# Whole-array loads for four of sixteen channel groups in the forward transform over h

## The chip, the cores and the metric

One Trainium2 chip, one program on all 8 of its cores. The time is the device time in microseconds (us) of the slowest core. Each core has TensorE (PE, with its weight loads shown as PEld), VectorE (DVE), ScalarE (ACT), GpSimd (POOL), SyncE (SP, which issues transfers) and 16 DMA engines. No core exchanges data with another.

## The reference, cut to what matters

The input x has shape (64, 64, 64, 32): depth d, height h, width w, channels c. Four layers follow each other, each of the form x + conv(groupnorm(x)):

```python
X = jnp.fft.rfftn(x, s=(127, 127, 127), axes=(0, 1, 2), norm='ortho')   # layer 0: 3-D spectrum
oc1 = jnp.einsum('dhwi,iodhw->dhwo', X[:16, :16, :16, :], w1s)           # and three more corners
y = jnp.fft.irfftn(out_ft, s=(127, 127, 127), axes=(0, 1, 2), norm='ortho')[:d, :h, :w, :]
```

Layer 1 is a spline per channel, layer 2 a 3 by 3 convolution of signs, layer 3 a 2-D spectral mix. The change touches only the first step of layer 0: the transform over h of the raw x, of which 17 frequencies are kept.

## The kernel before, in words

All arithmetic of the transforms is fp32 on TensorE, and the trace shows each fp32 matmul as two passes, each with its own weight load. There are three stages.

**Forward stage** (`phase_forward`, names beginning with A_). Every core transforms the whole x. It goes through x in 32 pairs of depths, `n` = 0 to 31 (in the loops `s`). A pair is a tile of 128 partitions (2 depths of 64 rows h) with 64 x 32 elements (w, c). For each pair:

- SP loads the pair (1 MB) into one of six buffers `X`; the load for pair s + 6 is issued once POOL, ACT and DVE have read pair s (`used`). Quarters of the first weight tiles of the next stage (`load_piece`) are put in between.
- POOL reorders it in three copies (line 379), and ACT the last four channels (`order_last`, line 317), from w-then-c into channel order, in `XN` (the trace calls it L_once), double-buffered. In `XN` the 64 columns of channel 2g are followed by those of channel 2g + 1.
- DVE takes statistics of the raw pair (`statistics`, line 391, eight instructions).
- TensorE does `over_h` (line 470): for each of 16 groups `g` (two channels) it multiplies the group's columns, as weights, by the table `fh` of 68 columns. There are three PSUM banks, `BANKS`: groups 0 to 5, 6 to 10 and 11 to 15. ACT copies each bank to `rows`.
- TensorE does `over_w` (line 481) on the rows of the pair before: 4 matmuls of 272 columns, on the two column tiles of 64. ACT copies one result to `turn`, and DVE adds and subtracts (`spectra`, line 401) into the spectrum `L_modes`.
- At eight places (`MEAN_AT`, `VAR_AT` and the end) TensorE also does `means` (line 492) or `spreads` (lines 499 and 500), with weights of 128 columns.

TensorE's order in the forward stage is written out by hand: `over_h(s, 0)`, then (if due) means or spreads, `over_w(s - 1)`, `over_h(s, 1)`, `over_h(s, 2)`. Once all pairs are done, 32 chunks are transposed on TensorE (`turn_chunk`, line 510) and put back by ACT and DVE (`put_back`).

**Depth stage** (`phase_depth`, names B_). POOL and DVE normalise the spectrum, TensorE transforms over depth (line 754), multiplies by the layer's weights (`products`, line 780, 64 tiles of 2 MB, the first seven of which are loaded during or behind the forward stage) and transforms back (line 794). SP issues the load of tile 7 after the first product, and each later one when a product has freed its buffer.

**Image stage** (`phase_images`, names C_). The rest, on the core's own eight depths. Two of its lines are used below: 1746, a matmul on two column tiles of 64, and right behind it and without a wait 1748, a matmul with weights of 128 columns and 16 moving columns.

Of the kernel before, what the change touches and what calls it, by code (L numbers as in the profile page):

```python
# [232 lines left out]
def phase_forward(nc, x, consts, l0):  # L233
# [5 lines left out]
    with ExitStack() as ctx:  # L239
# [5 lines left out]
        XN = [ordered[:, half * ROW:(half + 1) * ROW].rearrange("p (c w) -> p c w", c=C) for half in range(2)]  # L245
        rows = [pl.sb(f"rows{p}", [128, G, 2, KHP * PAIR]) for p in range(2)]
        turn = [pl.sb(f"turn{p}", [128, 8 * KHP * PAIR]) for p in range(2)]
        fh = pl.sb("fh", [128, 2 * PAIR * KHP])
        fw = pl.sb("fw", [128, 2, 64])
        ident = pl.sb("ident", [128, 128])  # L250
        P_h = [pl.ps(f"ph{b}") for b in range(3)]
# [12 lines left out]
        MEAN_AT = {st.BATCH * q + 9: q for q in range(3)}  # L264
        VAR_AT = {st.BATCH * q + 11: q for q in range(3)}
        OURS = 14
        FULL = 8 * KHP * PAIR
        CHUNKS = 2 * M
        RING = [*P_h, *P_z[0], *P_z[1]]
# [10 lines left out]
        @block.sync  # L280
        def _(sp):
            def load(s):
                sp.dma_start(X[s % BUFS], xv[s]).then_inc(x_in[s % BUFS], 16)

            def used(n):
                sp.wait_ge(s_order, len(BANKS) * (n + 1))
                sp.wait_ge(s_order_act, n + 1)
                sp.wait_ge(st.s_bn, n + 1)

            load(0)  # L290
            sp.dma_start(fh[:], consts["fh0"]).then_inc(s_const, 16)
            load(1)
            sp.dma_start(fw[:], consts["fw0"]).then_inc(s_const, 16)
            load(2)
            for dst, name in ((st.avg, "avg0"), (st.mine, "mine0"), (ident, "ident")):
                sp.dma_start(dst[:], consts[name]).then_inc(s_stat_in, 16)
            for s in range(3, BUFS):
                load(s)
            for dst, name in ((l0.fd, "fd0"), (l0.ed, "ed0"), (l0.diag, "diag8"), (l0.box, "box0")):
                sp.dma_start(dst[:], consts[name]).then_inc(l0.tables_in, 16)  # L300
            for s in range(NP - BUFS):
                used(s)
                load(s + BUFS)
                if s in PIECE_AT:
                    l0.load_piece(sp, *PIECE_AT[s])
            for half, n in ((l0.EARLY, NP - 5), (l0.EARLY + 1, NP - 3), (l0.RING, NP - 1), (l0.RING + 1, None)):
                if n is not None:
                    used(n)
                else:
                    sp.wait_ge(s_h, len(BANKS) * NP)  # L310
                for piece in range(l0.PIECES):
                    l0.load_piece(sp, half, piece)

        @block.scalar
        def _(act):
            def copy(dst, src):
                return act.activation(dst, src, ACT.Copy)  # L317
# [10 lines left out]
            def keep_turned(n):  # L328

                act.wait_ge(s_w, n + 1)  # L330
                if n >= 2:
                    act.wait_ge(s_z, 2 * (n - 1))
                copy(turn[n % 2][:, :], P_z[n % 2][1][:, 0:FULL]).then_inc(s_turn, 1)

            def order_last(n):

                act.wait_ge(x_in[n % BUFS], 16 * (n // BUFS + 1))
                if n >= 2:
                    act.wait_ge(s_h, len(BANKS) * (n - 1))
                copy(XN[n % 2][:, 2 * OURS:].rearrange("p c w -> p w c"),  # L340
                     X[n % BUFS].rearrange("p (w c) -> p w c", c=C)[:, :, 2 * OURS:]).then_inc(s_order_act, 1)

# [26 lines left out]
        def _(pool):  # L369
            pool.memset(warm[:], 1.0).then_inc(s_warm, 1)  # L370
            pool.memset(st.mhalf[:], -0.5).then_inc(st.s_mh, 1)
            for n in range(NP):
                pool.wait_ge(x_in[n % BUFS], 16 * (n // BUFS + 1))
                by_channel = X[n % BUFS].rearrange("p (w c) -> p c w", c=C)
                for b, (lo, hi) in enumerate(BANKS):
                    if n >= 2:
                        pool.wait_ge(s_h, len(BANKS) * (n - 2) + b + 1)
                    hi = min(hi, OURS)
                    pool.tensor_copy(XN[n % 2][:, 2 * lo:2 * hi], by_channel[:, 2 * lo:2 * hi]).then_inc(s_order, 1)  # L379
# [5 lines left out]
        def _(dve):  # L385
# [8 lines left out]
            def spectra(n):  # L394
# [3 lines left out]
                for sign, op in ((0, ALU.add), (1, ALU.subtract)):  # L398
                    straight, turned = [t[:, 0:FULL].rearrange("p (g h d) -> p g h d", g=8, d=PAIR)[:, :, sign:sign + M]
                                        for t in (P_z[n % 2][0], turn[n % 2])]  # L400
# [51 lines left out]
        @block.tensor  # L452
        def _(pe):
            def keep_warm(times):

                for n in range(times):
                    pe.matmul(P_z[1][1][:, :], warm[:, 0:128], warm[:, :], start=True, stop=True)

            def over_h(n, b):

                pe.wait_ge(s_order, len(BANKS) * n + b + 1)
                if b == len(BANKS) - 1:
                    pe.wait_ge(s_order_act, n + 1)
                if n >= 1:
                    pe.wait_ge(s_rows, len(BANKS) * (n - 1) + b + 1)
                lo, hi = BANKS[b]
                width = 2 * PAIR * KHP
                for g in range(lo, hi):
                    for c2 in range(2):
                        ins = pe.matmul(P_h[b][c2 * 64:c2 * 64 + 64, (g - lo) * width:(g - lo + 1) * width],  # L470
                                        XN[n % 2][:, 2 * g + c2], fh[:, :], start=True, stop=True, tile_position=(0, c2 * 64))
                ins.then_inc(s_h, 1)

            def over_w(n):

                pe.wait_ge(s_rows, len(BANKS) * (n + 1))
                if n >= 2:
                    pe.wait_ge(s_z, 2 * (n - 1))
                for ri in range(2):
                    for half in range(2):  # L480
                        ins = pe.matmul(P_z[n % 2][ri][half * 64:half * 64 + 64, 0:FULL], fw[:, ri],  # L481
                                        rows[n % 2][:, half * 8:half * 8 + 8, ri], start=True, stop=True,
                                        tile_position=(0, half * 64))
                ins.then_inc(s_w, 1)

            def means(q):

                pe.wait_ge(st.s_bn, st.BATCH * (q + 1))
                if q >= 1:
                    pe.wait_ge(st.s_own, 2 * q)  # L490
                    pe.wait_ge(st.s_dev, q)
                pe.matmul(st.p_mean, st.avg[:, :], st.batch(q).rearrange("p n a s -> p (n a) s")[:, :, 1::3],
                          start=True, stop=True).then_inc(st.s_pmean, 1)

            def spreads(q):

                pe.wait_ge(st.s_dev2, q + 1)
                pe.wait_ge(st.s_own, 2 * q + 1)
                pe.matmul(st.p_var, st.avg[:, :], st.dev2[:].rearrange("p n g -> p (n g)"), start=True, stop=False)
                pe.matmul(st.p_var, st.avg[:, :], st.batch(q).rearrange("p n a s -> p (n a) s")[:, :, 2::3],  # L500
                          start=False, stop=True).then_inc(st.s_pvar, 1)

            def turn_chunk(c):

                j, quad = divmod(c, 2)
                if c >= len(RING):
                    before = c - len(RING)
                    pe.wait_ge(s_back[("act", "dve")[before % 2]], before // 2 + 1)
                for g in range(4):
                    ins = pe.transpose(RING[c % len(RING)][:, g * 128:g * 128 + 128],  # L510
                                       by_pair[:, j, 4 * quad + g].rearrange("p s d -> p (s d)"), ident[:, :])
                ins.then_inc(s_t, 1)

            pe.wait_ge(s_warm, 1)
            keep_warm(39)
            pe.wait_ge(s_const, 32)
            for s in range(NP + 1):
                if s < NP:
                    over_h(s, 0)
                if s == 1:  # L520
                    pe.wait_ge(s_stat_in, 48)
                if s in MEAN_AT:
                    means(MEAN_AT[s])
                if s in VAR_AT:
                    spreads(VAR_AT[s])
                if s == NP:
                    means(3)
                if s >= 1:
                    over_w(s - 1)
                if s < NP:  # L530
                    over_h(s, 1)
                    over_h(s, 2)
            pe.wait_ge(s_z, 2 * NP)
            for c in range(CHUNKS):
                turn_chunk(c)
                if c == 1:
                    spreads(3)
# [1537 lines left out]
```

## Time and profile before

| | |
|---|---|
| time, median of 3 runs | 856.94 us (855.61 to 857.45) |
| the profiled execution, its own time | 859.96 us |
| its span, slowest core (core 6) | 858.2 us |
| spans of the eight cores | 845.8 to 858.2 us |
| busy in the span: PE, PEld, DVE, ACT, POOL | 74%, 49%, 63%, 33%, 33% |
| forward stage on core 6: first `over_h` to last `over_w` | 13.0 to 146.6 us |
| first load of the depth stage's own | 180.5 us |

The busy shares are averages over three stages with different limits. In rows, "x24" is the count of instructions, and "128*64 128x68" means weights of 128 rows by 64 columns and 68 moving columns. An idle time is followed by what ended it; "issue" is time in which the engine waited for nothing that the profile shows. A matmul's recorded duration includes its way through the array, so matmuls in a row overlap, and their pace is read from the length of a row of them: length less one duration, divided by the count less one.

### The profile page before, as it was taken

What the parts mean: (1) busy time and instruction counts of PE and PEld (TensorE: products, weight loads), DVE (VectorE), ACT (ScalarE), POOL (GpSimd) and SP (SyncE); (2) the same over time, 40 slices, a digit from 0 to 9 for tenths busy, and PEclk for the clock granted to TensorE, in tenths of its full rate; (3) what the DMA queues carried; (4) which work ended last, traced back from release to release, by engine and by line L of the source; (5) the groups of instructions that cost most, each with busy time, mean ns of one, the idle gap of its engine ahead of it and who ended that gap; (6) DMA issues with size and microseconds to landing.
All of it is one profiled execution on the core that took longest, in us unless ns stands there. A gap on an engine that the chain in (4) does not pass through costs nothing. (4 is left out here: it accounts for less than half of the span.)

```text
span 858.2 us, 20966 instructions; the slowest of 8 cores (845.8 to 858.2 us)
## 1 busy us (share of the span) xinstructions
PE 636.4 (74%) x8935; PEld 420.1 (49%) x8935; DVE 539.4 (63%) x1084; ACT 280.5 (33%) x467; POOL 279.5 (33%) x300
## 2 busy tenths in 40 slices
PE   8878788779556676657766655647899989999667
PEld 4666676746424343334434323335245443457566
DVE  2987777888725466566655486415888788744214
ACT  3555454421301110111111011003768666743111
POOL 5898884596999000000000000005322224110000
PEclk9999998879956776786677778757899999999788
DMA  8999998349999999999999999445493335543543
GB/s 262 324 338 338 334 310 299 98 171 324 299 326 340 337 339 340 347 339 331 342 341 344 336 337 338 173 126 169 113 228 101 104 79 144 153 126 91 110 148 150
DMA packets 47000, 211.31 MB, mean 246 GB/s; under 512 B 16488, under 2 KB 27080, under 8 KB 33468
## 3 DMA queue, kind: packets, MB, share of 16 engines
q1 hardware_dynamic: 39462, 199.83, 71.6%
q0 software_dynamic: 2528, 6.25, 2.7%
q10 hardware_dynamic: 4918, 3.89, 1.6%
q8 instruction: 71, 1.16, 0.5%
q14 instruction: 21, 0.17, 0.1%
HBM read 183.22 MB, written 9.44 MB: 225 GB/s over the span
## 5 line engine op out<-in xcount | busy, mean ns | idle before, releaser
L780 PE MATMUL B_pm<-L_w,B_sz 128*32 128x256 f32 x1984 | 169.3, 501 | 123.7 <-DMA L_w<-in_L_conv_w 120.6
L780 PEld LDWEIGHTS B_pm<-L_w,B_sz 128*32 128x32 f32 x1984 | 75.3, 136 | 199.9 <-issue 95.5
L699 DVE TENSOR_TENSOR B_cross<-B_pm,L_diag 128x1024 f32<-128x1024 f32 x63 | 77.2, 1225 | 127.0 <-PE B_pm L780 125.4
L666 ACT ACTIVATE B_sz<-B_pd 32x256 f32<-32x256 f32 x128 | 47.8, 374 | 223.0 <-PE B_pd L754 220.3
L582 POOL DMA_DIRECT2D K_im<-B_y x2 | 1.4, 683 | 281.1 <-ACT B_y L666 281.1
L470 PE MATMUL A_ph<-A_fh,L_once 128*64 128x68 f32 x2048 | 75.2, 230 | 20.7 <-issue 13.3
L470 PEld LDWEIGHTS A_ph<-A_fh,L_once 128*64 128x64 f32 x2048 | 72.7, 142 | 28.6 <-issue 15.2
L704 DVE TENSOR_REDUCE B_r<-B_cross 128x128 f32<-128x1024 f32 x63 | 76.9, 1220 | 2.2
L379 POOL COPY L_once<-L_w 128x768 f32<-128x768 f32 (+2 forms) x60 | 71.6, 1240 | 9.9 <-DMA L_w<-in_x 5.7
L1383 ACT ACTIVATE C_square<-C_wk,K_shut 128x2048 f32<-128x2048 f32 x32 | 63.2, 1995 | 7.5 <-DVE C_wk L1532 6.2
L754 PEld LDWEIGHTS B_pd<-L_fd,L_modes 64*128 64x128 f32 x512 | 57.5, 308 | 16.1 <-issue 16.1
L754 PE MATMUL B_pd<-L_fd,L_modes 64*128 64x128 f32 x512 | 60.6, 399 | 5.4 <-DVE L_modes L599 5.4
L1768 PE MATMUL C_pu<-C_square,K_cb 128*32 128x512 f32 x384 | 53.3, 626 | 12.2 <-DVE C_ub L1545 11.4
L734 DVE COPY B_sz<-B_pd 32x256 f32<-32x256 f32 x120 | 50.8, 423 | 17.7 <-PE B_pd L754 14.4
L317 ACT ACTIVATE A_rows<-A_ph 128x340 f32<-128x340 f32 (+1 forms) x96 | 44.6, 482 | 37.9 <-PE A_ph L470 37.3
L391 DVE BATCH_NORM_STATS2 A_bn<-L_w 128x6 f32<-128x256 f32 x160 | 54.0, 410 | 0.0
L1775 PE MATMUL C_pf<-C_square,K_ca 128*32 128x512 f32 x384 | 52.7, 617 | 0.0
L379 POOL COPY L_once<-L_once 128x768 f32<-128x768 f32 (+2 forms) x36 | 42.9, 1245 | 12.7 <-DMA L_once<-in_x 12.0
L666 ACT ACTIVATE B_y<-B_py 128x128 f32<-128x128 f32 x32 | 8.9, 277 | 114.2 <-PE B_py L794 113.9
L481 PE MATMUL A_pz<-A_rows,A_fw 128*64 128x272 f32 x256 | 40.8, 434 | 4.9 <-issue 3.8
L596 POOL TENSOR_TENSOR L_modes<-L_modes,B_part 128x256 f32<-128x256 f32 x60 | 43.3, 743 | 2.4
L1532 DVE TENSOR_SCALAR C_wk<-C_copies,K_low,K_high 128x2048 f32<-128x2048 f32 x32 | 43.9, 1401 | 0.0
(196 smaller groups left out, 968.1 us busy)
## 6 DMA issues: line engine op xcount, KB each, us to landing
L_w<-in_L_conv_w SPq DMA_DIRECT2D x56, 2048.0 KB, 27.5
L_w<-in_x SPq DMA_DIRECT2D x20, 1024.0 KB, 16.7
L_once<-in_x SPq DMA_DIRECT2D x12, 1024.0 KB, 14.4
L_w<-in_L_conv_w SPq DMA_DIRECT2D x20, 512.0 KB, 15.1
C_copies<-C_xt SPq DMA_DIRECT2D x40, 128.0 KB, 4.1
L_once<-in_L_conv_w SPq DMA_DIRECT2D x8, 512.0 KB, 9.5
C_four<-in_x_own SPq DMA_DIRECT2D x4, 1024.0 KB, 10.2
C_copies<-in_L_conv_W SPq DMA_DIRECT2D x2, 2048.0 KB, 9.2
```

The source lines that it names most:

```text
L379: pool.tensor_copy(XN[n % 2][:, 2 * lo:2 * hi], by_channel[:, 2 * lo:2 * hi]).then_inc(s_order, 1)
L391: ins = dve.bn_stats(st.bn[:, s, pair, :], by_group[:, :, pair])
L470: ins = pe.matmul(P_h[b][c2 * 64:c2 * 64 + 64, (g - lo) * width:(g - lo + 1) * width], XN[n % 2][:, 2 * g + c2], fh[:, :], start=True, sto ...
L666: return act.activation(dst, src, ACT.Copy)
L699: dve.tensor_tensor(cross[:], P_m[half][:, :].rearrange("p (n b) -> p n b", b=8), l0.diag[:].unsqueeze(1).broadcast_to([128, 128, 8]), ALU ...
L704: dve.tensor_reduce(R[t % 2][:, 2 * half:2 * half + 2].rearrange("p k s o -> p (k s o)"), cross[:], AX_X, ALU.add).then_inc(s_r, 1)
L734: operands(dve, lambda d, s: dve.tensor_copy(d, s), 1, t // 2 + 1)
L754: ins = pe.matmul(P_d[:, kg * 128:kg * 128 + 128], by_depth[rows, 4 * quad:4 * quad + 4, :, :, :, kw, ri] .rearrange("p j a c g -> p (j a ...
L780: ins = pe.matmul(P_m[half][kg * 32:kg * 32 + 32, at:at + 256], SZ[kw % 2][:, 2 * half + k2, hh * 4 + kg, 2 * s:2 * s + 2] .rearrange("p r ...
L1383: act.activation(QK[n % 4], WK[n % 3], ACT.Square, bias=shut[:, n % KG:n % KG + 1]).then_inc(s_q, 1)
L1768: ins = pe.matmul(PU[w4 * C:w4 * C + C, :], CB[:, g], QK[n % 4][:, w4 * 512:w4 * 512 + 512], start=(g == 0), stop=(g == KG - 1), tile_posi ...
L1775: ins = pe.matmul(PF[w4 * C:w4 * C + C, :], CA[:, g], QK[n % 4][:, w4 * 512:w4 * 512 + 512], start=(g == 0), stop=(g == KG - 1), tile_posi ...
```

## The change

In `over_h`, for groups 0, 5, 6 and 11 (`WHOLE`) of each pair, the two matmuls with weights of 64 columns, each on a column tile of its own, become one matmul whose weights are the 128 columns of both channels. Its output, 128 partitions by 68 columns of the same bank, lies where the two outputs lay. The other twelve groups stay as they were, and so do all waits and increments.

```diff
+        WHOLE = (0, 5, 6, 11)
...
                 for g in range(lo, hi):
+                    at = slice((g - lo) * width, (g - lo + 1) * width)
+                    if g in WHOLE:
+                        ins = pe.matmul(P_h[b][:, at], XN[n % 2][:, 2 * g:2 * g + 2].rearrange("p c w -> p (c w)"),
+                                        fh[:, :], start=True, stop=True)
+                        continue
                     for c2 in range(2):
-                        ins = pe.matmul(P_h[b][c2 * 64:c2 * 64 + 64, (g - lo) * width:(g - lo + 1) * width],
+                        ins = pe.matmul(P_h[b][c2 * 64:c2 * 64 + 64, at],
                                         XN[n % 2][:, 2 * g + c2], fh[:, :], start=True, stop=True, tile_position=(0, c2 * 64))
```

In TensorE's written order group 5 is the last before `over_w` (or means, or spreads), group 6 the first behind it, and groups 15 and 0 are neighbours from one pair to the next. So no two whole groups are neighbours.

## Rows read from the trace of the kernel before

**Rows 1.** Spans and granted clock by core.

```profile
core 4: 857.9 us, clock 0.857
core 6: 858.2 us, clock 0.837
```

**Rows 2.** Busy time by stretch: engines, then PEclk, DMA share, GB/s.

```profile
13.00:146.60 133.60, 109.54 (x2324) 92.28 (x2324) 108.08 (x329) 69.54 (x161) 110.46 (x93) 0.94 0.95 323
150.00:182.00 32.00, 23.47 (x202) 20.75 (x203) 26.55 (x39) 12.49 (x24) 21.43 (x18) 0.77 0.22 68
182.00:540.00 358.00, 235.99 (x2506) 142.18 (x2502) 217.41 (x335) 52.88 (x149) 85.39 (x107) 0.76 0.99 335
```

**Rows 3.** Groups by line, 13 to 147 us: busy, mean ns | idle before.

```profile
L391 DVE BATCH_NORM_STATS2 A_bn<-L_w 128x6 f32<-128x256 f32 x160 | 54.0, 410 | 0.0
L391 DVE BATCH_NORM_STATS2 A_bn<-L_once 128x6 f32<-128x256 f32 x96 | 32.3, 410 | 16.9 <-DMA A_ident<-table_ident 16.9
L401 DVE TENSOR_TENSOR L_modes<-A_pz,A_turn 128x256 f32<-128x256 f32 x62 | 23.2, 417 | 18.2 <-ACT A_turn L317 18.1
```

**Rows 4.** Who waited for whom, 13 to 147 us: total, times, longest.

```profile
PE A_ph L470 <- issue: 13.3, 10, 2.2
PE A_ph L470 <- POOL L_once L379: 5.8, 7, 2.2
PE A_pz L481 <- issue: 3.8, 2, 2.1
```

**Rows 5.** Timeline of PE: start, length, and what.

```profile
13.00 2.82 PE L470 MATMUL A_ph<-A_fh,L_once 128*64 128x68 f32 x88 [1.54 <-DMA A_fw<-table_fw]
...
92.06 1.14 PE L481 MATMUL A_pz<-A_rows,A_fw 128*64 128x272 f32 x8
```

**Rows 6.** Timeline of all engines, 56.5 to 58 us, a spreads.

```profile
56.56 0.52 PE L470 MATMUL A_ph<-A_fh,L_once 128*64 128x68 f32 x10 [1.02 <-issue]
...
57.01 0.30 PEld L499 LDWEIGHTS A_pstat<-A_dev,A_avg 128*128 128x128 f32 x2
57.01 0.49 PE L499 MATMUL A_pstat<-A_dev,A_avg 128*128 128x128 f32 x2
...
57.22 0.30 PEld L500 LDWEIGHTS A_pstat<-A_bn,A_avg 128*128 128x128 f32 x2
...
57.77 0.20 PEld L481 LDWEIGHTS A_pz<-A_rows,A_fw 128*64 128x64 f32 x4 [0.24 <-ACT A_rows L317]
```

**Rows 7.** Timeline of PE and PEld, 682 to 683.5 us.

```profile
682.06 1.08 PE L1746 MATMUL C_pb<-C_rows,K_fw 128*64 128x512 f32 x4
683.07 0.40 PE L1748 MATMUL C_pb<-C_own,K_dc 128*128 128x16 f32 x2
...
683.07 0.30 PEld L1748 LDWEIGHTS C_pb<-C_own,K_dc 128*128 128x128 f32 x2 [0.81 <-issue]
683.40 0.16 PEld L1768 LDWEIGHTS C_pu<-C_square,K_cb 128*32 128x32 f32 x8
```

**Rows 8.** One line's durations in ns, min/median/max, for four lines.

```profile
L470 PEld LDWEIGHTS A_ph<-A_fh,L_once x2048: 132/137/231, 13.0 to 143.7; 128*64 128x64 f32 x187
L470 PE MATMUL A_ph<-A_fh,L_once x2048: 219/223/321, 13.0 to 143.7; 128*64 128x68 f32 x187
...
L481 PE MATMUL A_pz<-A_rows,A_fw x256: 391/392/716, 16.9 to 145.9; 128*64 128x272 f32 x128
...
L1746 PE MATMUL C_pb<-C_rows,K_fw x32: 592/618/643, 680.7 to 793.9; 128*64 128x512 f32 x32
...
L1748 PEld LDWEIGHTS C_pb<-C_own,K_dc x16: 186/188/189, 681.7 to 794.6; 128*128 128x128 f32 x16
```

**Rows 9.** DMA, 13 to 147 us: the instructions' queue, and x loads to landing.

```profile
q8 instruction: 18, 0.29, 0.9%
...
L_w<-in_x SPq DMA_DIRECT2D x16, 1024.0 KB, 17.3
```

**Rows 10.** Timeline of PE, 68.5 to 72 us.

```profile
69.01 0.52 PE L470 MATMUL A_ph<-A_fh,L_once 128*64 128x68 f32 x11
71.56 0.63 PE L470 MATMUL A_ph<-A_fh,L_once 128*64 128x68 f32 x14 [2.04 <-issue]
```

**Rows 11.** Groups by line, 182 to 540 us.

```profile
L780 PE MATMUL B_pm<-L_w,B_sz 128*32 128x256 f32 x1856 | 157.7, 499 | 115.4 <-DMA L_w<-in_L_conv_w 115.4
...
L754 PE MATMUL B_pd<-L_fd,L_modes 64*128 64x128 f32 x470 | 55.4, 396 | 0.0
```

**Rows 12.** Timeline around the first load of the depth stage.

```profile
180.47 0.33 SPq L222 DMA_DIRECT2D L_w<-in_L_conv_w  x1
```

**Rows 13.** Busy time by stretch, two stretches behind long pauses of PE.

```profile
71.60:77.00 5.40, 5.40 (x104) 4.92 (x106) 2.71 (x9) 2.74 (x6) 5.09 (x5) 0.68 1.01 341
102.70:107.00 4.30, 4.30 (x71) 4.12 (x72) 3.28 (x10) 2.19 (x5) 2.83 (x4) 0.60 0.96 328
```

## The prediction

> **What bounds the kernel now.** I began with the spans by core: cores 4 and 6 end last, so a change of time has to show there [rows 1]. The busy time by stretch then gives the three stages different limits [rows 2]. From 182 to 540 us the DMA share is 0.99 and TensorE's only idle time is 115.4 us for weight tiles [rows 11]: that stretch lasts as long as its transfers do, and it starts when the first product is done, because SP issues its first load then, at 180.47 us [rows 12]. Between 150 and 182 us the DMA share is 0.22: the seven tiles loaded ahead are there, nothing of the later stream is under way, and a chain of transposes, statistics and normalisation runs behind the last `over_w` at 146.6 us. So a delay of the end of the forward stage goes into the total at its full size, and a gain too. No slack lies behind it.
>
> The forward stage, 133.6 us long, is the place to look. None of its resources is full: DMA share 0.95, POOL 110.5 us busy, DVE 108.1 us [rows 2]. Per pair of depths DVE needs 8 x 0.41 + 2 x 0.417 = 4.1 us, 131 us for 32 pairs [rows 3], and its idle 18.1 us are waits for ACT's `turn`, that is, for TensorE's `over_w`. TensorE's own work I count from the pace of its passes. 88 passes over h take 2.82 us with the last one 0.22 us long, so one pass every 2.60 / 87 = 0.030 us; 8 passes over w take 1.14 us with the last 0.39, so 0.75 us for three steps of two passes; 0.05 of it is a first load that nothing hides (below), which leaves 0.23 a step [rows 5, 8]. A pair of depths has 64 and 8 passes: 64 x 0.030 + 4 x 0.23 = 2.83 us, 90.6 us for 32. A spreads takes 57.77 - 57.01 + 0.09 = 0.85 us [rows 6] and a means, with half of its passes, about 0.6; four means and three spreads fall inside the loop, 5 us. TensorE could do the stage in 96 us; it is stretched to 133.6 by waits, among them 17.1 us of "issue" pauses and 5.8 us for POOL [rows 4]. So TensorE has at most 38 us to give away, and part of these are pauses that are its own.
>
> **What a whole group costs.** Removed per whole group: four passes of 0.030 = 0.12 us. Both channels' passes run side by side on their column tiles, so the two tiles together already use the array's full width. Added: two passes with loads of 128 columns. What such a pass costs between neighbours on column tiles, three rows show.
>
> The switch in. In a run over h a load starts about one step of 0.06 us after the last pass of its tile. Ahead of a spreads the last pass over h starts at 56.56 + 0.52 - 0.22 = 56.86 and the first load of 128 columns at 57.01, that is 0.15 later [rows 6]. The same surplus stands where no wait is involved: the last pass of line 1746 starts at 682.06 + 1.08 - 0.59 = 682.55, its 512 columns take 512 x 0.03 x 2 / 68 = 0.45 us at the pace over h (by 229 ns for 272 columns 0.43), and line 1748's load starts at 683.07, 0.52 after it [rows 7, 8]. So a switch of form costs about 0.09 us in which nothing streams.
>
> The whole passes and the switch out. From line 1748's first load at 683.07 to the next load on column tiles at 683.40 are 0.33 us, for two loads of 128 columns, two times 16 moving columns and the second switch [rows 7]. The two loads start 0.30 - 0.19 = 0.11 us apart [rows 7, 8], longer than the 0.06 us for which 68 columns stream: the load sets the pace now, and only the last pass's columns are exposed. For 68 columns instead of 16 that adds 52 x 0.06 / 68 = 0.045 us, so 0.37 us. Then the first load of 64 columns behind the switch is not hidden either: four such loads take 0.20 us where one is recorded at 0.14, so the second pair of them starts some 0.05 us after the first [rows 6, 8].
>
> Sum: 0.09 + 0.37 + 0.05 = 0.51 us instead of 0.12, so +0.39 us for each whole group. No two of them are neighbours, so all four pay in full: 1.57 us per pair of depths, 128 x 0.39 = 50 us in the stage. Where means or spreads stand behind group 5, seven times, one switch and one exposed load fall away: about -1 us.
>
> At this place the Trainium skill has a rule that would give another sum. "TensorE: Matmul & The Clock Gate", Part 3, "What overlaps and what doesn't", states that a weight load overlaps matmuls in flight only if their row groups differ. All loads here take all four row groups, so by it no load would overlap, and a whole group would take 0.09 + 0.11 + 0.06 + 0.11 + 0.06 + 0.09 + 0.05 = 0.57 us and the stage 7 us more than my sum. The trace speaks against it: in the spreads two loads of 128 columns start 0.11 us apart while the first pass streams its 128 columns [rows 6], and the pace of 0.06 us for two passes side by side leaves no room for a load in turn [rows 5].
>
> Another of its rules, "TensorEngine Tiling (Array Packing)", "Key Properties", says that changing the tiling mode, not only the tile, drains TensorE. The switches above agree, with 0.09 us each; by that rule the change buys eight drains per pair, and without it the sum would be 23 us lower (256 x 0.09).
>
> **What that does to the stage.** TensorE's work per pair goes from 2.83 to 2.83 + 1.57 = 4.4 us. That is more than DVE's 4.1 us and more than POOL's 110.5 / 31 = 3.6 us, so TensorE becomes the bound. Its 38 us of slack can't absorb all of it. The new end of the last `over_w`: start 13.0, plus 32 x 4.4 = 140.6, plus means and spreads 4: 157.6 us, against 146.6. That is +11 us with no pause at all. POOL may run two pairs ahead and the x loads six, so waits on them should vanish: an x load takes some 17 us from issue to landing [rows 9], four pairs. ACT's copies lie beside TensorE's longer banks.
>
> What remains are the "issue" pauses. They come with the instruction queue: 18 packets of 16 KB in the stage [rows 9], and a typical one has TensorE stop in mid-bank for 2.04 us with no wait of its own [rows 10]. I take them as TensorE running out of instructions. The change issues 8 passes fewer per pair, 256 in all, and as many loads: 512 of 2 x (2,048 + 256) = 4,608 instructions, so 16 packets instead of 18. How long a pause is depends on how fast TensorE uses up its reserve. Before, it did 72 passes in 2.83 us, 25 per us, and paused up to 2.2 us. In the depth stage it does 2,506 passes in 358 - 115 us, 10 per us, at the same DMA load, and has no such pause at all on either of its lines [rows 2, 11]. After the change it does 64 passes in 4.4 us, 14.5 per us, nearer to 10 than to 25. The bounds are 0 and 17.1 us; I take 4 us, some 0.25 us for each packet. The clock fell to 0.68 and 0.60 in the stretches right behind pauses of over 2 us [rows 13]; without such pauses I expect it to stay at the full level, so I add nothing for it.
>
> End of the stage: 157.6 + 4 = 161.6, +15 us. The chain behind it and the later stages move by as much. The profiled execution's 859.96 us become 875; it lies 3.0 above the median of 856.94, so the median becomes 872.0 us, 1.7% more. The likeliest case alone has a range of 866 to 879 (no pause at all to twice my pauses and a few us of other waits).
>
> **The rivals.**
>
> *Cheap switches, partly hidden (13%).* If a switch costs much less when no wait or increment stands beside it, a whole group costs about half the surplus, 0.2 us. TensorE then needs 3.6 us per pair, below DVE's 4.1, and the surplus of 25 us goes largely into its slack: +2 to +8 us, 859 to 865. For it: only one line shows the switch in without a wait. Against: that line shows the same 0.09.
>
> *Hidden altogether (6%).* The same with a surplus under 0.1 us: DVE and DMA keep setting the stage's pace, within 0.2% of before (855.2 to 858.7). Within 0.2% is about what a measurement of this kernel can't tell from no change. Nothing in the rows speaks for so small a surplus.
>
> *Faster (7%).* Fewer instructions mean two refills less, 2 x 2 us, and shorter pauses elsewhere: 852 to 855. This decides if a whole group costs under 0.12 + 0.03 us (4 us / 128 groups); the nearest row, line 1748 with its 0.33 us for 16 columns, lies far above.
>
> *The pauses stay (14%).* If TensorE's reserve is fixed in time and not in instructions, 16 pauses of up to 2 us each and slow clock behind them, as now, come on top of 157.6: another 17 to 25 us. The median would be 882 to 893.
>
> *Loads do not overlap (5%).* The rule of Part 3 above, as a mechanism of this kernel: 128 x 0.06 = +7 us on my forecast, 879.
>
> *The clock falls (5%).* With eight gaps per pair TensorE streams for a smaller share of the time. With a third of TensorE's 141 us at the 0.6 seen behind pauses [rows 13], 47 us become 78, and the forecast 903; a sixth gives 888. Against it: the pauses that came ahead of those stretches should shrink.
>
> The likeliest case holds 50%. Range 860 to 888: it leaves out faster, most of hidden, and the top of the last cases. Faster 0.07, within 0.2% 0.06, slower 0.87.
>
> **What would show it.** Loads of 128 columns of the h line about 0.11 us apart, 0.15 us behind the last pass on tiles; a group of them 0.5 us in all; the last `over_w` near 161 us; idle time of TensorE on POOL almost gone, and waits of POOL, ACT and DVE for TensorE grown; "issue" pauses well under 17 us; the depth stretch as long as before. I am wrong if the last `over_w` ends below 152 us (switches cheaper), if the pauses stay (then near 175), or if the stretch from 182 us on shrinks by what the forward stage loses.

## The result and the profile after

The changed kernel takes 870.51 us (median of 4 runs, 867.18 to 890.20); before takes 857.20. The ratio is 1.0132, with a 95% interval of 1.0092 to 1.0171: 1.3% slower. One of the four runs, that of 890.20 us, is left out of the ratio, as a whole die showed a lower clock in it, and the median of the other three is 869.50. Forecast were 872.0 us and 860 to 888.

The profiled execution took 869.50 us, against 859.96 before. Its spans by core, then busy time by stretch (columns as in [rows 2]), core 0:

```profile
core 0: 867.7 us, clock 0.870
core 6: 864.5 us, clock 0.868
```

```profile
13.00:158.00 145.00, 144.66 (x2068) 108.63 (x2067) 109.44 (x329) 75.18 (x162) 111.29 (x93) 1.00 0.92 297
```

Beside [rows 2]: TensorE is busy for 144.66 of 145 us, its clock is at the full level throughout on this core (0.94 before, on core 6), and the transfers have room now, 0.92 at 297 GB/s against 0.95 at 323. VectorE and GpSimd have the same work in a longer stretch. TensorE has become the bound. The timeline of PE and PEld of one pair of depths:

```profile
91.73 0.69 PE L476 MATMUL A_ph<-A_fh,L_once 128*64 128x68 f32 x15
92.34 0.44 PE L472 MATMUL A_ph<-A_fh,L_once 128*128 128x68 f32 x2
92.71 0.69 PE L476 MATMUL A_ph<-A_fh,L_once 128*64 128x68 f32 x16
93.34 0.44 PE L472 MATMUL A_ph<-A_fh,L_once 128*128 128x68 f32 x2
93.71 1.14 PE L487 MATMUL A_pz<-A_rows,A_fw 128*64 128x272 f32 x8
94.77 0.44 PE L472 MATMUL A_ph<-A_fh,L_once 128*128 128x68 f32 x2
95.14 0.69 PE L476 MATMUL A_ph<-A_fh,L_once 128*64 128x68 f32 x16
95.77 0.44 PE L472 MATMUL A_ph<-A_fh,L_once 128*128 128x68 f32 x2
96.13 0.69 PE L476 MATMUL A_ph<-A_fh,L_once 128*64 128x68 f32 x16
```

```profile
92.34 0.30 PEld L472 LDWEIGHTS A_ph<-A_fh,L_once 128*128 128x128 f32 x2
92.71 0.55 PEld L476 LDWEIGHTS A_ph<-A_fh,L_once 128*64 128x64 f32 x16
93.34 0.30 PEld L472 LDWEIGHTS A_ph<-A_fh,L_once 128*128 128x128 f32 x2
```

Every pair repeats this. The run of passes on column tiles at 92.71 comes back at 97.12 (96.13 and one step of 0.99), so the period is 4.41 us; the prediction had 4.40. Behind a run the last pass starts at 92.71 + 0.69 - 0.22 = 93.18 and the wide load at 93.34: 0.16 us later, as in [rows 6]. From the first wide load to the next narrow one are 0.37 us (92.34 to 92.71).

The waits, 13 to 160 us, core 0:

```profile
DVE L_modes L402 <- ACT A_turn L318: 31.0, 29, 1.7
...
POOL L_once L380 <- PE A_ph L476: 14.6, 25, 1.1
PEld A_ph L472 <- issue: 12.8, 31, 0.4
POOL L_once L380 <- PE A_ph L472: 7.8, 24, 0.6
```

Of the "issue" pauses of PE in [rows 4] none is left. The 12.8 us on the load side are 31 gaps of 0.4 us, one per pair: the transform over w has its loads behind it, and the wide load of group 6 comes only once the 272 columns have streamed and the form has changed. VectorE's wait through ACT has grown from 18.2 to 31.0 us, GpSimd waits for TensorE instead of the reverse. The instruction queue, and the first load of the depth stage, answering to [rows 9] and [rows 12]:

```profile
q8 instruction: 16, 0.26, 0.8%
```

```profile
189.31 0.33 SPq L222 DMA_DIRECT2D L_w<-in_L_conv_w  x1
```

Over all eight cores, the last `over_w` ended at 142.5 to 147.8 us before and ends at 156.3 to 160.7 now. The mean stage, from the first matmul over h to the last over w, was 133.4 us and is 145.1: +11.7 us, where the total has +11.3 (857.20 x 0.0132). The first load of the depth stage moved from between 174.9 and 180.5 to between 188.8 and 192.9 us.

### The profile page after: what moved, and what is told of

It is laid out like the page before. It is cut to its first block and busy times, and to the rows that moved or that the text cites. A ratio compares the mean times of both kernels' runs of the same rounds, so it can differ in the third digit from the quotient of the medians.

```text
span 867.7 us, 20454 instructions; the slowest of 8 cores (855.9 to 867.7 us)
## 1 busy us (share of the span) xinstructions
PE 673.3 (78%) x8679; PEld 435.0 (50%) x8679; DVE 541.0 (62%) x1084; ACT 285.9 (33%) x467; POOL 280.2 (32%) x300
## 5 line engine op out<-in xcount | busy, mean ns | idle before, releaser
L786 PE MATMUL B_pm<-L_w,B_sz 128*32 128x256 f32 x1984 | 171.7, 507 | 122.1 <-DMA L_w<-in_L_conv_w 119.0
L476 PE MATMUL A_ph<-A_fh,L_once 128*64 128x68 f32 x1536 | 66.7, 229 | 0.0
L760 PEld LDWEIGHTS B_pd<-L_fd,L_modes 64*128 64x128 f32 x512 | 57.4, 308 | 16.4 <-issue 16.4
L1774 PE MATMUL C_pu<-C_square,K_cb 128*32 128x512 f32 x384 | 55.6, 650 | 12.3 <-DVE C_ub L1551 11.5
L740 DVE COPY B_sz<-B_pd 32x256 f32<-32x256 f32 x120 | 50.7, 423 | 18.1 <-PE B_pd L760 14.8
L476 PEld LDWEIGHTS A_ph<-A_fh,L_once 128*64 128x64 f32 x1536 | 53.1, 136 | 6.8
L472 PE MATMUL A_ph<-A_fh,L_once 128*128 128x68 f32 x256 | 56.1, 301 | 0.3 <-DMA A_fw<-table_fw 0.3
L472 PEld LDWEIGHTS A_ph<-A_fh,L_once 128*128 128x128 f32 x256 | 38.1, 188 | 20.5 <-issue 12.8
## 6 DMA issues: line engine op xcount, KB each, us to landing
L_once<-in_x SPq DMA_DIRECT2D x12, 1024.0 KB, 10.3
```

Of the source, the lines that this page charges most:

```text
L472: ins = pe.matmul(P_h[b][:, at], XN[n % 2][:, 2 * g:2 * g + 2].rearrange("p c w -> p (c w)"), fh[:, :], start=True, stop=True)
L476: ins = pe.matmul(P_h[b][c2 * 64:c2 * 64 + 64, at], XN[n % 2][:, 2 * g + c2], fh[:, :], start=True, stop=True, tile_position=(0, c2 * 64))
L760: ins = pe.matmul(P_d[:, kg * 128:kg * 128 + 128], by_depth[rows, 4 * quad:4 * quad + 4, :, :, :, kw, ri] .rearrange("p j a c g -> p (j a ...
L786: ins = pe.matmul(P_m[half][kg * 32:kg * 32 + 32, at:at + 256], SZ[kw % 2][:, 2 * half + k2, hh * 4 + kg, 2 * s:2 * s + 2] .rearrange("p r ...
L1774: ins = pe.matmul(PU[w4 * C:w4 * C + C, :], CB[:, g], QK[n % 4][:, w4 * 512:w4 * 512 + 512], start=(g == 0), stop=(g == KG - 1), tile_posi ...
```

## The experiments

Unless said otherwise the edits are of `WHOLE` in the changed kernel. Ratios are to the kernel before, with 95% intervals.

**Four whole groups as neighbours.**

```diff
-        WHOLE = (0, 5, 6, 11)
+        WHOLE = (6, 7, 8, 9)
```

> Four whole groups as in the change, but neighbours: 6, 7, 8 and 9. Theory A (the price is made of switches of form, 0.09 us each way with a first load that nothing hides, and of loads of 128 columns that set a pace of 0.107 us): one switch in and one out per pair of depths, 0.09 + 8 x 0.107 + 0.06 + 0.09 + 0.05 = 1.15 us where 0.48 stood, so TensorE needs 2.83 + 0.67 = 3.5 us per pair, less than VectorE's 4.1. The stage is no longer TensorE's, and the time is within 3 us of before (ratio 0.997 to 1.004). Theory B (each whole group costs its 0.39 us wherever it stands, because the wide load or the wide pass is what is slow): 4.4 us per pair, and the time is that of the change, ratio 1.013.

Measured: 849.47 us, ratio 0.9907 (0.9879 to 0.9936). Theory B is refuted, and neither theory had it faster. Theory A's price is right, its time is not. PE's timeline and the stretch, core 6:

```profile
92.30 1.64 PE L476 MATMUL A_ph<-A_fh,L_once 128*64 128x68 f32 x48
93.79 1.14 PE L487 MATMUL A_pz<-A_rows,A_fw 128*64 128x272 f32 x8
94.86 1.11 PE L472 MATMUL A_ph<-A_fh,L_once 128*128 128x68 f32 x8
95.89 1.10 PE L476 MATMUL A_ph<-A_fh,L_once 128*64 128x68 f32 x29
```

```profile
13.00:138.00 125.00, 121.22 (x2060) 97.23 (x2054) 109.01 (x330) 75.97 (x163) 110.54 (x93) 1.00 1.00 335
```

From the first wide load to the next narrow one are 95.89 - 94.86 = 1.03 us; with the switch in (0.09) and the unhidden load (0.05) the four groups cost 1.17 us, 0.29 each instead of 0.51. A pair takes TensorE 1.49 + 1.07 + 1.03 = 3.6 us. The last `over_w` ends at 136.6 to 139.5 us, 8 us earlier than before, although TensorE has 3.6 - 2.83 = 0.8 us more to do per pair. The DMA share is 1.00 and the clock full: the "issue" pauses went here too (two are left on this core, 1.3 us, and none over 0.45 us on the others).

**All sixteen groups whole.** `WHOLE = tuple(range(16))`.

> All sixteen groups whole: only two switches per pair of depths are left, around the transform over w. Theory A: 32 passes at 0.107 us are 3.42 us, plus 0.06 for the last pass's columns, two switches of 0.09 and one load of 0.05 and one of 0.107 less the pace already counted, 3.7 us; with 0.92 us over w TensorE needs 4.63 us per pair, the last transform over w ends near 13 + 148 + 3 = 164 us, and the time is 17 to 19 us over before (ratio 1.020 to 1.022). Theory B (0.39 us for each whole group, now sixteen): 2.83 + 6.3 = 9.1 us per pair, over 150 us more, ratio 1.18. Theory C (only the switches cost, a wide load nothing): 3.1 us per pair, no slower than before.

Measured: 908.45 us, ratio 1.0569 (1.0503 to 1.0634), outside every expectation. On seven of the eight profiled cores the stage takes 156.8 us, and their spans are 857.7 to 876.9 us. There theory A's count holds roughly, with the size off: PE and PEld of core 0,

```profile
91.76 3.51 PE L472 MATMUL A_ph<-A_fh,L_once 128*128 128x68 f32 x30
```

```profile
91.81 3.32 PEld L472 LDWEIGHTS A_ph<-A_fh,L_once 128*128 128x128 f32 x29
```

a wide load in a long run comes every (3.32 - 0.19) / 28 = 0.112 us, not 0.107, and a pair takes 4.78 us. Theories B and C fall. The last `over_w` ends at 168.6 to 170.1 us on these seven, where theory A had 164. The eighth core, core 7, decides the time:

```profile
13.00:60.00 47.00, 46.21 (x216) 39.38 (x217) 19.02 (x57) 12.65 (x27) 22.76 (x19) 0.54 0.78 259
60.00:120.00 60.00, 60.00 (x285) 50.95 (x284) 24.02 (x73) 15.92 (x35) 24.89 (x21) 0.54 0.37 132
120.00:218.00 98.00, 96.80 (x802) 82.77 (x802) 67.10 (x202) 46.99 (x102) 64.39 (x54) 1.00 0.65 238
```

```profile
13.79 7.28 PE L472 MATMUL A_ph<-A_fh,L_once 128*128 128x68 f32 x44 [1.49 <-DMA A_fw<-table_fw]
```

Its granted clock is at the lower of the two levels (1.2 GHz) from 16.4 to 115.4 us, and its stage takes 203.2 us. It had no pause right ahead of the fall: behind a wait of 1.49 us for a table its matmuls of whole groups ran without interruption from 13.8 us on. Neither was there a pause ahead of the rise. That wait is the longest of the eight cores' (the others 0.74 us at most), and in the changed kernel too the one core whose clock fell at the start, core 6, had the longest, 1.42 us. But before, cores waited up to 1.89 us there, and their clock fell at 22.8 us at the earliest. So what lowers the clock here, and what holds it for 99 us, is open: the other seven cores ran the same instructions at the full level. In each of the four runs one to two cores, not always the same, end over 890 us with a lower mean clock than most others. What is shown is that the clock can stay low while TensorE is issued wide loads and short streams back to back.

**Two isolated whole groups.** `WHOLE = (0, 6)`.

> Only two isolated whole groups, 0 and 6. Theory A prices them at 0.39 us each: TensorE needs 2.83 + 0.79 = 3.6 us per pair, below VectorE's 4.1, so the surplus is absorbed and the time is within 3 us of before (ratio 0.997 to 1.004). A theory in which each whole group adds its 0.39 us to the stage, whether or not TensorE is its bound, gives half of the change's surplus, +5.6 us, ratio 1.0065. The pauses of TensorE in mid-bank (30 us in all before, none after the change) should be shorter than before, if they depend on how fast it uses up its instructions: 64 + 4 passes in 3.6 us are 19 per us, between 25 and 14.5.

Measured: 853.47 us, ratio 0.9957 (0.9933 to 0.9981). Slightly faster, so theory A's bounds are missed by a little, and the proportional theory (1.0065) is refuted. "Issue" pauses over 0.45 us add up to 5.8 us per core, against 22.9 before. The expectations, here and below, count more widely: every interval of over 0.6 us from one start of a matmul to the next, whatever ended it. That count is 29.6 us before, 10.3 here and 0 with the change.

**An extra matmul without tile position.** In the kernel before:

```diff
+        AGAIN = (0, 5, 6, 11)
...
+                    if g in AGAIN:
+                        ins = pe.matmul(P_h[b][0:64, (g - lo) * width:(g - lo + 1) * width],
+                                        XN[n % 2][:, 2 * g], fh[:, :], start=True, stop=True)
```

> All groups on column tiles as before; behind groups 0, 5, 6 and 11 channel 2g is computed once more, same weights of 64 columns and same result, but without a tile position. If what costs is the switch of the array's form (theory A), each extra matmul costs two switches of 0.09, its own two passes of 0.06 and two unhidden loads of 0.055, about 0.4 us: TensorE at 4.4 us per pair, ratio near 1.013 as in the change although no load is wider than 64 columns. If the form follows from the 64 columns and not from the tile position, or if only the 128-column load costs, the extra matmul costs 0.12 us: 3.3 us per pair and no change of time (ratio 0.997 to 1.004).

Measured: 864.80 us, ratio 1.0097 (1.0068 to 1.0126). The time is between the two branches and nearer to the first (1.013); the timeline of PEld says that the mechanism is the second's, whose "no change of time" is missed:

```profile
91.74 0.14 PEld L471 LDWEIGHTS A_ph<-A_fh,L_once 128*64 128x64 f32 x2
91.80 0.20 PEld L474 LDWEIGHTS A_ph<-A_fh,L_once 128*64 128x64 f32 x2
91.86 0.73 PEld L471 LDWEIGHTS A_ph<-A_fh,L_once 128*64 128x64 f32 x20
```

Line 474, the extra matmul, is entered and left at the usual step of 0.06 us: no switch. This load of 64 columns behaves as on the column tile, although no position is named. So the extra work is 4 x 0.12 us per pair, 15 us in all, and the stage grew by 9.1 us (133.4 to 142.6). Of the rest, the pauses gave 2.7 us (22.9 to 20.2), and 5.3 us less at the lower clock (14.0 to 8.7) about as much again: hardly anything was absorbed. TensorE's slack before was smaller than I had it, since its pauses stayed.

These four left a new question: what are the pauses, and why do whole groups end them?

**Longer passes, no whole group.** In the kernel before, with the table filled by two loads instead of one:

```diff
-        fh = pl.sb("fh", [128, 2 * PAIR * KHP])
+        LONG = 96
+        fh = pl.sb("fh", [128, LONG])
...
-            sp.dma_start(fh[:], consts["fh0"]).then_inc(s_const, 16)
+            sp.dma_start(fh[:, 0:68], consts["fh0"]).then_inc(s_const, 16)
+            sp.dma_start(fh[:, 68:LONG], consts["fh0"][:, 0:LONG - 68]).then_inc(s_const, 16)
...
-                        ins = pe.matmul(P_h[b][c2 * 64:c2 * 64 + 64, (g - lo) * width:(g - lo + 1) * width],
+                        ins = pe.matmul(P_h[b][c2 * 64:c2 * 64 + 64, (g - lo) * width:(g - lo) * width + LONG],
...
-            pe.wait_ge(s_const, 32)
+            pe.wait_ge(s_const, 48)
```

> Every pass over h stays on its column tile, but streams 96 columns of the table instead of 68 (the 28 further ones are a repetition; the next group writes over them). No whole group, no switch, no fewer instructions; only the pace is slower: two passes side by side take 96 x 0.06 / 68 = 0.084 us, TensorE works 32 x 0.084 + 0.92 = 3.6 us per pair, 72 passes, 20 per us, where before it was 25. Theory P (the pauses in mid-bank come from TensorE using up its instructions faster than they are brought, so a slower pace shortens them): pauses of about 12 us in the stage, as with two isolated whole groups (19 per us, 9 to 13 us), and a time of 850 to 857 us, ratio 0.993 to 1.000, although 24 us of work were added. Rival Q (the pauses were shortened by the whole groups' drains or by their fewer instructions, not by the pace): pauses stay at 30 us, the stage grows by some 15 us beyond before, ratio 1.015.

Measured: 858.13 us, ratio 1.0013 (0.9982 to 1.0043). PE's waits, 13 to 147 us, core 7:

```profile
PEld A_ph L472 <- issue: 11.8, 9, 2.6
PE A_ph L472 <- issue: 10.4, 8, 2.4
```

24 us of work were added by the pace, and the stage grew by 2.0 us; the pauses fell from 22.9 to 9.7 us per core (29.6 to 13.1 by the count of the expectations, which had 12), and time at the lower clock from 14.0 to 2.1 us. Q is refuted; P's pauses come out, its time is at the edge.

**Two together.** `WHOLE = (7, 8)`.

> Whole groups 7 and 8 only, as neighbours: 0.09 + 4 x 0.107 + 0.06 + 0.09 + 0.05 = 0.72 us where 0.24 stood. TensorE works 3.3 us per pair, 68 passes, 20.5 per us. Theory P: pauses of 10 to 15 us instead of 30; work 106 + 5 and pauses 12 end the stage near 13 + 123 + some waits = 138 to 142 us, ratio 0.992 to 0.997. If the pauses went only because of the four whole groups, they stay at 25 us or more here and the time is that of before or above.

Measured: 851.00 us, ratio 0.9926 (0.9886 to 0.9967); last `over_w` at 138.1 to 141.8 us, pauses 7.1 us (11.4 by the count of the expectations). Both are as theory P had them.

**Three apart.** `WHOLE = (0, 6, 11)`.

> Whole groups 0, 6 and 11, all isolated, at 0.39 us each: TensorE works 2.83 + 1.18 = 4.0 us per pair, 66 passes, 16.5 per us. Work 128 + 5 us and pauses of 0 to 3 us end the stage at 146 to 149 us, where it ended before (142 to 148 on the eight cores): ratio 0.998 to 1.004. Were it the count of switches as such, and not TensorE's sum of work and pauses, that decides, this kernel would lie between two apart (0.9957) and the change (1.0132) by the line, at 1.004 to 1.006.

Measured: 857.89 us, ratio 1.0000 (0.9969 to 1.0031). Three isolated groups cost nothing and the fourth 1.3%: a line through the count of switches is refuted. The stage took 134.5 to 137.0 us on six cores and ended at 146.5 to 150.2, about where it was forecast; it took 141.4 and 141.8 on the two that were at the lower clock for 6.8 us.

**Six together.** `WHOLE = (6, 7, 8, 9, 10, 11)`.

> Whole groups 6 to 11 as neighbours: 0.09 + 12 x 0.107 + 0.06 + 0.09 + 0.05 = 1.57 us where 0.71 stood, TensorE works 3.7 us per pair, 60 passes, 16 per us. Work 118 + 5 and no pause end at 136 us if TensorE decides. With four together the last transform over w ended at 137 to 139 us with a DMA share of 1.00; so if the transfers decide there, this kernel ends at the same 137 to 139 us and has the same ratio of 0.989 to 0.993. If TensorE's pauses and work decided there, it would be 3 us slower than four together for its 6 us more of work, less the 4 us of pauses left.

Measured: 849.37 us, ratio 0.9896 (0.9820 to 0.9972), no slower than four together. The last `over_w` ends at 139.6 to 141.2 us, though, not at 137 to 139, and the stage is longer, 127.8 against 125.2 us, with TensorE busy all of it:

```profile
13.00:140.00 127.00, 126.77 (x1940) 103.65 (x1934) 108.98 (x329) 75.32 (x161) 109.93 (x93) 1.00 0.99 335
```

So TensorE and the transfers are level there, and the bound I gave to the transfers alone is not quite right. The total, the time of the slowest core, does not show the 2.6 us; its interval is wide enough to hold them, and the mean over the cores, in the table below, has 1.3 of them.

**The pauses, side by side.** Means over the eight cores of the profiled executions, worked out from their traces: passes per us, from the passes of a pair and the most common period from one `over_w` to the next; "issue" pauses of PE over 0.45 us; time at the lower clock; and length of the stage. The last column is the change of the eight cores' mean span against before, over the executions that the ratios rest on; that of the change is taken against the same executions of before as four together.

| kernel | passes per us | pauses, us | lower clock, us | stage, us | ratio | mean span, us |
|---|---|---|---|---|---|---|
| before | 72 / 2.87 = 25.1 | 22.9 | 14.0 | 133.4 | 1 | |
| extra matmul | 80 / 3.28 = 24.4 | 20.2 | 8.7 | 142.6 | 1.0097 | +7.9 |
| longer passes | 72 / 3.56 = 20.2 | 9.7 | 2.1 | 135.4 | 1.0013 | +0.4 |
| two together | 68 / 3.38 = 20.1 | 7.1 | 1.7 | 127.8 | 0.9926 | -7.9 |
| two apart | 68 / 3.61 = 18.8 | 5.8 | 3.4 | 133.2 | 0.9957 | -0.8 |
| four together | 64 / 3.59 = 17.8 | 0.2 | 0.9 | 125.2 | 0.9907 | -7.6 |
| three apart | 66 / 4.01 = 16.5 | 0.6 | 1.7 | 137.0 | 1.0000 | +0.9 |
| six together | 60 / 3.80 = 15.8 | 0.3 | 0.0 | 127.8 | 0.9896 | -6.3 |
| the change | 64 / 4.41 = 14.5 | 0.0 | 0.9 | 145.1 | 1.0132 | +13.9 |
| all whole, seven cores | 40 / 4.79 = 8.4 | 0.0 | 0.0 | 156.8 | | |
| all whole, core 7 | | 0.0 | 99.0 | 203.2 | 1.0569 | +27.4 (eight cores) |

The pauses follow the pace, whatever makes it. It is not a lighter load of the transfers that ends them: the DMA share is 0.95 before and 1.00 with four together. And they are tied to the instruction queue: in the kernel before there are 110 of them on the eight cores, and 109 end between 2.1 and 3.1 us after a 16 KB packet of that queue starts. There are 145 such packets in the stage, so by chance about 15 of the pauses would end there. The packets, in turn, follow the number of TensorE's instructions: 18.1, 20.4, 17.0 and 16.5 per core before, with the extra matmul, with two together and with the change, where its passes and loads divided by 256 give 18.2, 20.2, 17.2 and 16.2. That TensorE then stands without instructions is the reading that fits all of this; the trace does not show its reserve. Two narrow windows of its DMA show such packets, at 68.9 to 69.5 us ahead of the pause that ends at 71.56 [rows 10], and at 100.0 to 100.4 us:

```profile
q8 instruction: 1, 0.02, 9.2%
```

```profile
q8 instruction: 1, 0.02, 14.5%
```

The stage is then a sum or a maximum. TensorE's work of 32 x 2.87 + 4 = 96 us, 29.6 of intervals between starts (22.9 of them the pauses) and about 7 for 14 us at the lower clock make 132 of the 133.4 us before: there was hardly any slack in it except the pauses. The same sum gives 132 for the 133.2 us of two apart, 132 for the 135.4 of longer passes and 135 for the 137.0 of three apart. With the pauses gone it is TensorE's work (the change: 141 + 4) or, below that, the transfers (four together: 1.00 at 335 GB/s).

The periods also give the price of a whole group. Isolated ones cost (3.61 - 2.87) / 2 = 0.37, (4.01 - 2.87) / 3 = 0.38 and (4.41 - 2.87) / 4 = 0.385 us each; among neighbours it is 0.26 for each of two, 0.18 of four, 0.16 of six and 0.12 of sixteen.

## Why the prediction was right, and where it was not

**The bound behind the stage.** Right: the stage's +11.7 us arrive as +11.3, and from the first own load of the depth stage at 189.31 to 547 us hardly anything differs in share or rate (0.99, 332 GB/s, against 0.99 and 335). In the experiments the slowest core's time follows the stage less closely: two apart has -0.2 us in the stage and -3.7 in the median, three apart +3.5 and none. Averaged over the eight cores, the spans follow it within 3 us in every kernel (-0.8 and +0.9 for these two). So part of the difference is that of a maximum from a mean; a profile is one execution, and what else moves these by 2 to 3 us is open.

**The price of a whole group.** Right: 0.39 us were forecast, and the period of 4.41 us gives 0.395 with the prediction's 2.83 for the pair before, 0.385 with the 2.87 that the trace has most often. That both parts are real, switches and load, follows from four together, where the same loads with two switches instead of eight have a surplus of 0.29 - 0.12 = 0.17 us each. "Cheap switches" falls with it: the wide load starts 0.16 us behind the last narrow pass in every pair, with no wait beside it. Loads that don't overlap would have put 0.11 + 0.06 + 0.11 + 0.06 + 0.09 = 0.43 us between the first wide load and the next narrow one, where the trace has 0.37, and 0.17 us between two wide loads, where it has 0.30 - 0.19 = 0.11; so that rival falls too. The Trainium skill's "TensorE: Matmul & The Clock Gate", Part 3, "What overlaps and what doesn't", states that a weight load overlaps matmuls in flight only if their row groups differ. For these shapes the traces do not agree, as the 0.37 and the 0.11 us show.

The switch itself took 0.16 - 0.06 = 0.10 us ahead of the wide load, against 0.09 forecast. The Trainium skill's "TensorEngine Tiling (Array Packing)", "Key Properties", states that changing the tiling mode drains TensorE. The trace agrees, with those 0.10 us in which no pass and no load starts. In these runs the switch came with the load of 128 columns and not with the missing position: the extra matmul had no position and no switch.

**TensorE becomes the bound, at 157.6 us.** Right: seven cores end at 156.3 to 158.0 us. The eighth, core 6, spent 6.8 us at the lower clock and ends at 160.7, so the clock was not quite at the full level everywhere.

**The pauses: the term that was mis-sized.** I took 4 us and kept 0 to 17.1 open. Measured: none. The mechanism was right (they shrink as TensorE uses its instructions up more slowly), the size wasn't: they are gone below some 18 passes per us, and I had put 14.5 between 10 without and 25 with them. That is the difference between the forecast end of 161.6 us and the 157.8 that came in the mean, and with it that between the 1.7% forecast (872.0 / 856.94 is rather 1.8%) and the 1.3% measured. That the median of 870.51 us stands nearer to the 872.0 than the ratio does is luck in which executions came.

**Slack and VectorE's share.** Two statements ahead of the sum were wrong without moving it. VectorE doesn't need 4.1 us per pair: 160 instructions of 410 ns are 54.0 us busy [rows 3], 0.34 each, as they overlap; 108.1 us in 32 pairs are 3.4 [rows 2]. So in the rival with half the surplus, and in theory A of four together and two apart, VectorE was not the bound that it was taken for. And TensorE's 38 us were not slack into which work could go: 23 us per core were pauses (17.1 on core 6 by the list of waits, which had the fewest), and they come with instructions that are used up fast. Only a slower pace gives them back: 15 us of work at nearly the old pace, the extra matmul, cost 9.1 us of stage, and 24 us that slowed it, the longer passes, cost 2.0. The change's 50 us of work cost only 11.7 because 22.9 us of pauses, other waits and about 7 us for the lower clock went. The prediction's end came out because it added up TensorE's new work from the start of the stage, and did not rest on the 38 us.

**The rivals.** "Faster" was given 7% on the ground of fewer refills, and with four isolated groups it fell. But its cause, the pauses, was the larger lever: whole groups among neighbours, at 0.17 us of surplus each, remove more than they cost. Three isolated groups come out as "hidden altogether", but not by its mechanism: each costs 0.38 us, and the pauses that go pay for it. "The pauses stay" is refuted by the waits; "the clock falls" happened here for 6.8 us on one core at the start of the stage, and badly on one core of eight with sixteen.

**The version that beats both** is four together, 849.47 us, with six together level: 0.9% under before and 2.2% under the change (0.9907 / 1.0132 = 0.978).

## What to carry to other kernels

Price a change of tile form by its neighbours: one group alone pays a switch in, a switch out and a first load each way that nothing hides, a run of them pays once. Before calling an engine's idle time slack, ask whether its pauses belong to its own work; pauses without a releaser that end 2 to 3 us after an instruction packet starts did here, and they vanished with a slower pace. A recorded duration is not a cost where instructions overlap: divide the busy time by the count. And where the time is that of the slowest of eight cores, look at their mean span too: here it followed the stage more closely.

## What the runs showed that was not expected

- TensorE with short passes on column tiles pauses behind packets of the instruction queue: 72 passes in 2.87 us cost 22.9 us of pauses in a stage of 133.4, and 64 in 3.59 us cost 0.2.
- Making each pass 41% longer (96 columns for 68) added 24 us of work and 2.0 us to the stage.
- Wide fp32 loads back to back come every 0.112 us at the full clock, and one core that was issued little else stayed at the lower clock for 99 us without a pause, while seven ran the same at the full level. In every run one or two cores were late with a low mean clock; why is open.
